# Paired long convolution: strided weight loads from a ring of eight raw tap tables

**Trace summary.** How to read it: one execution, slowest core, us unless ns; L and a number is a source line. 1 busy time by engine, 2 the same in 40 slices (tenths; PEclk the granted TensorE clock), 3 DMA queues, 4 the chain that set the end, 5 groups by cost and what they waited for, 6 DMA issues and landing times. The chain is left out here.

```text
span 3521.7 us, 58601 instructions
## 1 busy us (share of the span) xinstructions
PE 3036.0 (86%) x18408; PEld 2058.9 (58%) x18409; DVE 1916.4 (54%) x4802; ACT 1185.7 (34%) x2602; POOL 647.8 (18%) x674
## 2 busy tenths in 40 slices
PE   4857766799999918899799999979989999997998
PEld 1436656566666616666466666644546666664544
DVE  4746664411111158999677777733227777774343
ACT  1520022132323223333355555521115555553111
POOL 0000011122222203333222222210012212221211
PEclk9979986699999969999899999989989999998999
DMA  1049964011111151111101111011110111011121
GB/s 67 24 167 319 309 219 147 13 33 33 34 33 33 33 163 54 36 33 34 61 29 34 34 34 34 28 49 45 45 57 28 34 34 33 27 34 45 42 63 33
DMA packets 178316, 229.17 MB, mean 65 GB/s; under 512 B 17034, under 2 KB 136611, under 8 KB 178086
## 3 DMA queue, kind: packets, MB, share of 16 engines
q1 hardware_dynamic: 153884, 171.14, 15.2%
q10 hardware_dynamic: 17418, 37.76, 3.2%
q0 software_dynamic: 6912, 18.88, 1.7%
HBM read 187.15 MB, written 40.57 MB: 65 GB/s over the span
## 5 line engine op out<-in xcount | busy, mean ns | idle before, releaser
L238 POOL TENSOR_TENSOR win_inv_norm<-win_norm,win_minus_half 128x8 f32<-128x8 f32 x128 | 215.3, 1700 | 887.8 <-DVE win_norm L360 887.8
L280 ACT ACTIVATE win_probs<-win_masked,win_bias,win_q_gain 128x256 f32<-128x256 f32 x512 | 303.7, 597 | 8.5 <-issue 8.5
L509 PE MATMUL win_ps_s<-win_kT,win_qT 128*128 128x512 f32 x512 | 260.9, 613 | 27.3 <-DVE win_kT L377 22.6
L2281 PE MATMUL expert_ps_h<-first_w_up,expert_xT 128*128 x576 | 260.9, 596 | 0.9 <-DVE expert_xT L2251 0.6
L2316 PE MATMUL expert_ps_y<-first_low,expert_hT 128*128 x1152 | 260.7, 380 | 0.4 <-DVE expert_hT L2259 0.4
L538 PE MATMUL win_ps_o<-win_v,win_pT 128*128 128x64 f32 x2048 | 250.0, 270 | 0.0
L538 PEld LDWEIGHTS win_ps_o<-win_v,win_pT 128*128 128x128 f32 x2048 | 243.9, 192 | 0.0
L458 PE MATMUL win_ps_qk<-last_w_qkv,win_hT 128*128 128x512 f32 x512 | 234.1, 601 | 1.1 <-issue 1.1
L387 DVE CUSTOM_DVE_ANT_0 win_masked<-win_ps_s,win_mask 128x256 f32<-128x256 f32 x512 | 196.4, 421 | 63.2 <-issue 62.6
L2316 PEld LDWEIGHTS expert_ps_y<-first_low,expert_hT 128*128 128x128 f32 x1152 | 213.7, 190 | 26.8 <-issue 1.2
L765 ACT ACTIVATE ffn_act_g<-ffn_ps_g,ffn_bias_up 128x512 f32<-128x512 f32 x96 | 65.9, 686 | 426.8 <-PE ffn_ps_a L883 426.8
(11 more groups left out here) (267 smaller groups left out, 5601.9 us busy)
## 6 DMA issues: line engine op xcount, KB each, us to landing
first_low<-taps_by_start SPq DMA_DIRECT2D x64, 576.0 KB, 5.9
first_low<-taps_by_start ACTq DMA_DIRECT2D x64, 576.0 KB, 6.0
first_w_up<-expert_up SPq DMA_DIRECT2D x8, 1024.0 KB
first_low<-expert_down SPq DMA_DIRECT2D x8, 1024.0 KB
first_low<-out_rows SPq DMA_DIRECT2D x16, 512.0 KB, 8.7
win_rot<-rotary SPq DMA_DIRECT2D x64, 128.0 KB, 2.2
inner<-win_y SPq DMA_DIRECT2D x64, 128.0 KB, 1.7
ffn_x<-inner SPq DMA_DIRECT2D x16, 512.0 KB, 4.3
```

What stands on the lines that cost most here:

```text
L238: pool.tensor_tensor(inv_norm[:, a, :], norm2[:, a, :], minus_half[:, :], ALU.pow)\
L280: act.activation(probs[:, p % 2, j, :], masked[:, p % 2, j, :], ACT.Exp, bias=bias[:, p, j:j + 1], scale=q_gain[u][:, h:h + 1], accum_out= ...
L509: pe.matmul(ps_s[:, p % 2, :, :].rearrange("q j k -> q (j k)"), qT[:, p, :], kT[:, p, :, :, :].rearrange("d j a k -> d (j a k)"), start=Tr ...
L2281: mm = pe.matmul(ps_h[:, n, :], xT[:, k, :], w_up[:, cols], start=(k == 0), stop=(k == KT - 1))
```

**Starting point.**

| | before |
|---|---|
| time, median of 3 (lowest to highest) | 3521.6 us (3512.41 to 3522.83) |
| profiled execution: time, span | 3523.79 us, 3521.7 us |
| TensorE busy | 3036.0 us (86%) |
| VectorE busy | 1916.4 us (54%) |
| HBM traffic over the span | mean 65 GB/s |
| turning copies of VectorE (L1774) | 128, of 128 x 1152 elements |
| convolution matmuls (L1757) | 4608, first 225.6 us, last 488.5 us |
| tap tables fetched | 128 of 576.0 KB, median 5.9 us from issue to landing |

**Reference program.**

```python
x0, x1, v = jnp.split(uc, 3, axis=1)
k = _implicit_filter(...).T
v = v * x1
n = 2 * l
y = jnp.fft.irfft(jnp.fft.rfft(v, n=n) * jnp.fft.rfft(k, n=n), n=n)[..., :l]
v = y + v * filt_bias[None, :, None]
out = (v * x0).transpose(0, 2, 1)
return out @ w_out + b_out
```

**Patch.** VectorE's copy is gone. All eight slots are raw tables with a semaphore each; the queues load four tables each ahead of the loop (two each before), and load a slot again once TensorE has used it. The stationary operand is now `toep[n][:, h, :, j]`: 64 columns that lie 9 elements (36 bytes) apart, where they were side by side. TensorE waits for the load itself. The multiplication by `x0` comes after each group of eight pairs, in a loop.

```diff
@@ -1689,31 +1689,23 @@
                 tile_pairs(pe, GROUPS // 2, group)
 
 
-RING = 4
+RING = 8
 CONV_PAIRS = 8
 TAP_ROW = STARTS * SPANS
 PAIR_TAPS = 2 * STEP * SPANS
 
 
 def long_convolution(nc, taps_by_start, x0_tok, v_tok, spare, prefetch=None):
-
-
-
-
-
     with ExitStack() as stack:
         s = Scope(nc, stack, "conv")
-        slots = [spare[:, r * PAIR_TAPS:(r + 1) * PAIR_TAPS] for r in range(2 * RING - 1)]
+        slots = [spare[:, r * PAIR_TAPS:(r + 1) * PAIR_TAPS] for r in range(RING - 1)]
         slots.append(s.sbuf("slot", [P, PAIR_TAPS])[:, :])
-        raw = [x.rearrange("p (h q j) -> p h q j", h=2, q=STEP) for x in slots[:RING]]
-        toep = [x.rearrange("p (h j q) -> p h j q", h=2, j=SPANS) for x in slots[RING:]]
+        toep = [x.rearrange("p (h q j) -> p h q j", h=2, q=STEP) for x in slots]
         ps = s.psum("ps", [P, 2, CONV_PAIRS, STEPS])
         loaded = [s.sem(f"loaded{r}") for r in range(RING)]
-        turned = s.count("turned", CONV_PAIRS)
         used = s.count("used", CONV_PAIRS)
         multiplied = s.count("multiplied")
         groups = P // CONV_PAIRS
-        rounds = CONV_PAIRS // RING
 
         with nc.Block() as block:
 
@@ -1730,11 +1722,8 @@
                     prefetch(queue)
                 with queue.Fori(0, groups - 1) as g:
                     for n in range(which, CONV_PAIRS, 2):
-                        wait(queue, turned, g, n + 1)
-                        load(queue, g * CONV_PAIRS + n + RING, n % RING)
-                for n in range(which, CONV_PAIRS - RING, 2):
-                    wait(queue, turned, groups - 1, n + 1)
-                    load(queue, P - CONV_PAIRS + n + RING, n % RING)
+                        wait(queue, used, g, n + 1)
+                        load(queue, (g + 1) * CONV_PAIRS + n, n)
 
             @block.sync
             def _(sp):
@@ -1751,43 +1740,23 @@
                     g, n = divmod(pair, CONV_PAIRS)
                     if n == 0:
                         wait(pe, multiplied, g - 2)
-                    wait(pe, turned, g, n + 1)
+                    pe.wait_ge(loaded[n], (g + 1) * DMA)
                     for j in range(SPANS):
                         for h in (0, 1):
-                            mm = pe.matmul(ps[h * STEP:(h + 1) * STEP, g % 2, n, 2 * j:STEPS], toep[n % RING][:, h, j, :],
+                            mm = pe.matmul(ps[h * STEP:(h + 1) * STEP, g % 2, n, 2 * j:STEPS], toep[n][:, h, :, j],
                                            v_tok[:, h * P + pair, 0:STEPS - 2 * j],
                                            start=(j == 0), stop=(j == SPANS - 1))
                     mm.then_inc(used.sem, 1)
 
             @block.vector
             def _(dve):
-                for q in (turned, multiplied):
-                    q.prime(dve)
-
-                def turn(g, n):
-                    r = n % RING
-                    dve.wait_ge(loaded[r], (g * rounds + n // RING + 1) * DMA)
-                    if n < RING:
-                        wait(dve, used, g - 1, n + CONV_PAIRS - RING + 1)
-                    else:
-                        wait(dve, used, g, n - RING + 1)
-                    dve.tensor_copy(toep[r], raw[r].rearrange("p h q j -> p h j q")).then_inc(turned.sem, 1)
-
-                def multiply(g, u):
-                    wait(dve, used, g)
-                    x0 = x0_tok[:, bass.ds(g * CONV_PAIRS, CONV_PAIRS), :]
-                    dve.tensor_tensor(x0, ps[:, u, :, :], x0, ALU.mult).then_inc(multiplied.sem, 1)
-
-                def group(g, u, i, more):
-                    for n in range(RING):
-                        turn(g, n)
-                    if not first(g):
-                        multiply(g - 1, 1 - u)
-                    for n in range(RING, CONV_PAIRS):
-                        turn(g, n)
-
-                tile_pairs(dve, groups // 2, group)
-                multiply(groups - 1, 1)
+                multiplied.prime(dve)
+                with dve.Fori(0, groups // 2) as i:
+                    for u in (0, 1):
+                        g = i * 2 + u
+                        wait(dve, used, g)
+                        x0 = x0_tok[:, bass.ds(g * CONV_PAIRS, CONV_PAIRS), :]
+                        dve.tensor_tensor(x0, ps[:, u, :, :], x0, ALU.mult).then_inc(multiplied.sem, 1)
 
 
 QUAD = 4
```

**Outcome.** Run time went up by 1.3%.

The kernel became slower: 3564.07 us, median of 4 runs (3557.1 to 3566.7), against 3518.98 us before (3512.41 to 3522.83, 4 runs). The ratio is 1.0127, with a 95% interval of 1.0105 to 1.0149.

A forecast was written before the change was run, and what follows sets the result against it. The prediction took the DMA engines to bound the 271 us convolution; 8 us of DMA idleness, 5 us of dip and 2 to 3 us at the ends sum to about 15 us, giving 3506 us, between 3494 and 3552.

The forecast's parts named there:

- VectorE's 155 us of copies: Convolution: the VectorE copies that the change removes, claimed nearly all off the path, as VectorE waits 92.6 us for tables.
- weight columns set TensorE's pace: Convolution pairs: weight columns, not moving ones, set TensorE's pace, so a slower weight read goes straight into the 1.26 us pair.
- a load up to 1.4 times as slow: Strided weight loads: costs nothing, since a pair arrives only about every 1.8 to 2.0 us and TensorE has room.
- such a light load as the likelier case: Strided weight loads: no heavy penalty expected; chances 0.45 faster, 0.18 within 0.3%, 0.37 slower.
- VectorE reading the same 36-byte stride at 1.05 ns per element: VectorE's copies: 1214 ns for 1152 elements, said to speak against a heavy penalty, though no row shows TensorE strided.
- The other side's price: Convolution: weight read half as fast, pair about 2.2 us, TensorE bounds at 282 us, kernel near 3545 us; slower 0.37.
- the range: Whole kernel: the predicted time lies between 3494 and 3552 us.
- the wait behind the expert weights: Convolution, slower case: some 10 us of waiting behind the expert weights, added to 282 us of pairs.
- The gain: Convolution: about 15 us from the remaining DMA idleness and the tail, to 3506 us; chance of faster 0.45.
- a DMA share going from 0.96 to 1: Mid-convolution: eight tables in flight or in use take the DMA share to about 1, 4% of some 200 us, 8 us.
- the dip behind the expert weights: Convolution at 250 to 275 us: DMA share of 0.79 there, worth 5 us of gain.
- a copy and its hand-over at the ends: Both ends of the convolution: one copy and its hand-over saved at each, 2 to 3 us.

**Why the prediction was wrong.**

The main cause of the measured outcome is the stride of TensorE's weight loads. With 64 elements 36 bytes apart a load takes 218 ns where adjacent elements take 138, the spacing of the matmuls goes from 35 to 60.2 ns, a pair from 1.26 to 2.17 us, and TensorE bounds a stretch that DMA had bounded at a pair every 1.8 to 2.0 us. The stride put alone into the kernel before cost 1.2% (3559.9 against 3516.6 us), all but a few us of the change's loss; taken alone out of the changed kernel it gave back 74 us (3564.1 to 3490.2 us).

**What bounded the kernel before.** The prediction had DMA as the bound and VectorE's 155 us of copies off the path. That held: with the copies removed and a ring of four tables, read at adjacent elements, the kernel took 3528.3 us against 3519.4 us before on the same chip.

**What TensorE would bear.** The prediction said that weight columns set TensorE's pace and that a load up to 1.4 times as slow would cost nothing. The first half held: with the moving columns unchanged, the pace followed the load. But it then took such a light load as the likelier case, and this is the step that failed. It leaned on VectorE reading the same 36-byte stride at 1.05 ns per element, and took that for a read without a heavy penalty. The figure had nothing beside it: no copy of that size at adjacent elements stood in the trace. On TensorE the load itself became 1.6 times as long and the spacing 1.7 times, past the 1.4 it could bear. The Trainium skill, "Advanced Engine Details and Errata", section "Memory Cachelines", says that SBUF, the core's working memory, is read in lines of 16 bytes, that at least two hits on a line are needed to absorb the latency, and that a different line on every access is penalised. By that rule, the loads agree: 140 ns at two elements apart (two to a line), 177 at three, 208 to 218 at four to nine.

Whether VectorE pays for the stride too is open, and the trace of the kernel before leans to yes. Its operations on float32 in SBUF, in adjacent elements or runs of them, with the strided copy last (count, min/median/max in ns, first and last start, form):

```profile
L1628 DVE COPY gate_up<-gate_up x8: 160/168/170, 89.1 to 211.5; 128x12 f32<-128x12 f32 x8
L1631 DVE COPY gate_v_rev<-gate_v_rev x8: 226/226/228, 89.3 to 211.7; 128x128 f32<-128x128 f32 x8
L2096 DVE TENSOR_SCALAR route_same<-route_same x2: 293/294/294, 613.4 to 616.5; 128x256 f32<-128x256 f32 x2
...
L1774 DVE COPY first_low<-first_low x96: 1186/1211/1256, 224.3 to 484.6; 128x1152 f32<-128x1152 f32 x96
```

From 12 to 128 to 256 elements the time grows by 0.50 to 0.53 ns per element. Carried on to 1152 elements that gives 740 to 770 ns, an estimate from far smaller operations, one of them of another kind; the strided copy took 1211. No run copied 1152 adjacent elements on VectorE.

**The other side's price.** The prediction named a weight read half as fast as the strongest way to lose, at about 2.2 us a pair and 3545 us. The pair measured 2.17 us, but that the two agree is partly luck. By the prediction's own rule, that a slower weight read goes straight into the pair, a load twice as long gives 2 x 1.26 = 2.52 us; what was measured is a load 1.6 times as long. With the pair as good as right, the end still came at 3564 us, 12 us above the range. The mis-sized term is the wait behind the expert weights: it was put at some 10 us and was 22 us, as TensorE stood still from 244.3 to 266.4 us. Left out of that sum were the 5.8 us until the first table had landed and some 3 us of small terms, while the pairs came to 277 us and not 282. With the weights spread over the stretch the kernel took 3537.9 us, 26 us less.

**The gain.** The prediction expected 15 us: 8 from a DMA share going from 0.96 to 1, 5 from the dip behind the expert weights, and 2 to 3 from a copy and its hand-over at the ends. That a deeper ring helps DMA was right, the size was too small: read without the stride, the ring of eight took 3490.2 us, 26 us under before, with DMA at 358 to 377 GB/s in place of 309 to 320. A share of 0.96 was taken for near the ceiling. With more tables in flight the idle 4% went, and by estimate each packet also took less time: 0.96 x 16 engines at 312 GB/s is 113 ns per 2304-byte row, 1.03 x 16 at 369 GB/s is 103 ns. A ring of four without VectorE's copies fell back to 303 to 316 GB/s in mid-stretch, so this is the depth, not VectorE. In the changed kernel none of it could show, as TensorE asked for only 274 GB/s.

**What to carry to other kernels.**

Before a copy that rearranges weights is removed, ask what the stationary operand's columns then look like in memory: float32 columns two elements apart loaded as fast as adjacent ones here, four or more apart cost 70 to 80 ns per load of 64. A time per element that is measured with a stride says nothing of what the stride costs until the same engine's time at adjacent elements stands beside it. An engine off the path can be doing work that keeps the next one off the path; its saved time is worth nothing if that work lands on an engine with less room. And when the bound moves, re-price the waits that used to be hidden under the old bound, as the 22 us behind the prefetched weights.

**What the runs showed of the hardware.**

- With its columns 36 bytes apart TensorE's load of 64 float32 columns took 218 ns in place of 138, which is 1.25 ns more per column, at the full granted clock of 2.4 GHz.
- At the lower granted clock (0.50, which is 1.2 GHz) the stride cost the load nothing: adjacent columns took 227 ns in the kernel before, strided ones 218 in the changed kernel. The spacing was the same too, 59 ns: 36 adjacent-read matmuls in 2.13 us, 28 strided ones in 1.65 us. A stretch of each with its loads:

```profile
232.00:235.00 3.00, 2.57 (x50) 2.41 (x46) 0.08 (x1) 0.00 (x0) 0.00 (x0) 0.50 1.05 417
L1757 PEld LDWEIGHTS conv_ps<-first_high,conv_slot x36: 226/227/228, 232.4 to 234.2; 128*64 128x64 f32 x36
```

```profile
266.00:268.00 2.00, 1.65 (x28) 1.68 (x28) 0.00 (x0) 0.00 (x0) 0.00 (x0) 0.50 0.94 349
L1746 PEld LDWEIGHTS conv_ps<-first_high,first_low x28: 195/218/224, 266.3 to 267.9; 128*64 128x64 f32 x28
```

- The penalty levels off and does not grow with distance: 138, 140, 177, 216, 208, 208, 218, 218 ns at 1, 2, 3, 4, 5, 6, 8 and 9 elements apart. Why 5 and 6 are a little faster than 4, 8 and 9 stays open.
- A DMA share of 0.96 left room for some 17% more bytes: rings of four tables moved 303 to 320 GB/s in mid-stretch with or without VectorE's copies (315 from 275 to 475 us in the kernel before), a ring of eight 358 to 377 GB/s (368 from 275 to 425 us), at 576 KB a table.
